# Seven chunks instead of five multiplied on GpSimd, another loading order, and no transposes in the first statistics

### What is the reference?

```
g    = conv(group_norm(x, 32 groups of 2 channels), 2x2 kernel, stride 2)  # one gate per 2x2 block
v, i = top_k(g, 1254)                                    # per image, of 112 x 112 gates
gate = zeros.at[i].add(v), spread back over the 2x2 blocks
out  = x + group_norm(x) * gate                          # x: (16, 224, 224, 64) f32
```

### What does the change do?

Image 0 has chunks 1, 3 and 5 pooled instead of 1 and 3, image 1 chunks 1, 2, 3 and 5 instead of 1, 3 and 5. So eight half-row transposes fall away and eight half rows are squared and summed without one. Rows 8 and 9 of image 1 are loaded among rows 4 to 6. Image 0's statistics hold no transposes of image 1, two transposes follow the pooled part of `combine` instead of four around the statistics, the squares that VectorE did for one half row go to ScalarE, and the search rounds have another distribution of columns, turns and squares. `P_JOBS`, `V_JOBS` and the order of the stores stay.

```diff
--- before.py
+++ after.py
@@ -50,21 +50,19 @@
 
 STORED_IN_PARTS = (1, 2)
 
-SECOND_ROWS = [2, 0, 3, 1, 4, 5, 6, 7, 8, 9, 10]
+SECOND_ROWS = [2, 0, 3, 1, 4, 8, 5, 9, 6, 7, 10]
 FIRST_ROWS = [2, 3, 0, 1, 6, 7, 4, 5, 8, 9, 10, 11, 12, 13]
 
-DVE_SQUARES = [18]
-
-POOLED = [[1, 3], [1, 3, 5]]
+DVE_SQUARES = []
+
+POOLED = [[1, 3, 5], [1, 2, 3, 5]]
 
 ROUNDS_BESIDE_STATISTICS = 3
 
 
-BARE_ROUNDS = [13, 14, 15, 16]
-
-
-COLUMNS_BESIDE = {1: 4, 2: 2, 3: 5, 4: 3, 5: 8, 6: 6, 7: 9, 8: 7, 9: 10, 10: 12, 11: 11, 12: 13}
-SQUARES_BESIDE = [1, 2, 3, 4, 5, 6, 7, 8, 10, 11, 12, 13]
+TURNS_BESIDE = {1: 2, 2: 3, 3: 4, 4: 5, 5: 6, 6: 7, 10: 8, 11: 9, 12: 10, 13: 11}
+COLUMNS_BESIDE = {1: 2, 2: 3, 3: 4, 4: 8, 5: 5, 6: 9, 7: 6, 8: 7, 9: 10, 10: 11, 11: 12, 12: 13}
+SQUARES_BESIDE = {1: 1, 2: 1, 3: 1, 4: 1, 5: 1, 6: 1, 7: 2, 8: 2, 9: 2, 10: 1, 11: 1, 12: 1, 13: 1}
 
 
 def gating_kernel(nc, x, weights, out):
@@ -93,12 +91,19 @@
     FIRST_TURNS = TURNS * len(TURNED[0])
     SECOND_HALF = sum(i == 0 for i, _, _ in POOLED_HALVES)
 
-    POOLED_AT = [slice(p[0], p[-1] + 1, p[1] - p[0]) for p in POOLED]
-    TURNED_AT = [[slice(0, p[-1], 2), slice(p[-1] + 1, CHUNKS)] for p in POOLED]
-    assert all(list(range(CHUNKS))[at] == p for at, p in zip(POOLED_AT, POOLED))
-    assert all(sum((list(range(CHUNKS))[at] for at in ats), []) == t for ats, t in zip(TURNED_AT, TURNED))
+    def slices(chunks):
+
+        at = []
+        for c in chunks:
+            if at and len(at[-1]) == 1 or at and c - at[-1][-1] == at[-1][1] - at[-1][0]:
+                at[-1].append(c)
+            else:
+                at.append([c])
+        return [slice(g[0], g[-1] + 1, g[1] - g[0] if len(g) > 1 else 1) for g in at]
+
+    POOLED_AT, TURNED_AT = ([slices(c) for c in chunks] for chunks in (POOLED, TURNED))
     ALL_TURNS = len(TURN_LIST)
-    EARLY_TURNS = FIRST_TURNS + TURNS
+    EARLY_TURNS = FIRST_TURNS + 2
     PART = BLOCKS * GROUPS
     QUARTER = ROW // 4
     NORM = HEIGHT * WIDTH * (CH // GROUPS)
@@ -276,7 +281,12 @@
 
         def turn_beside(r):
 
-            return None if r in BARE_ROUNDS else EARLY_TURNS + r - 1 - sum(b < r for b in BARE_ROUNDS)
+            return FIRST_TURNS + TURNS_BESIDE[r] if r in TURNS_BESIDE else None
+
+        def squares_beside(r):
+
+            at = SECOND_HALF + sum(n for some, n in SQUARES_BESIDE.items() if some < r)
+            return range(at, at + SQUARES_BESIDE.get(r, 0))
 
         def act_squares(turns):
 
@@ -574,8 +584,8 @@
             for r in range(-1, ROUNDS):
                 if r > 0 and turn_beside(r) is not None:
                     turn_done(turn_beside(r))
-                if r + 2 in SQUARES_BESIDE:
-                    square_pixels(SECOND_HALF + SQUARES_BESIDE.index(r + 2))
+                for n in squares_beside(r + 2):
+                    square_pixels(n)
             copy_parts(len(TURNED_CHUNKS) - 1)
             deviations(1)
             copy_gates()
@@ -728,11 +738,11 @@
             pe.wait_ge(const_step, ALL_CONSTS)
             sums(0)
 
-            row(1, 0)
+            columns(1, 0)
             combine(0, TURNED[0])
-            for side in (0, 1):
-                turn(TURN_LIST.index((1, 1, side)))
-            assert SECOND_HALF + len(SQUARES_BESIDE) == len(POOLED_HALVES)
+            for kk in range(FIRST_TURNS, EARLY_TURNS):
+                turn(kk)
+            assert SECOND_HALF + sum(SQUARES_BESIDE.values()) == len(POOLED_HALVES)
 
             total(0, 0)
             columns(1, 1)
@@ -742,8 +752,8 @@
                     columns(1, COLUMNS_BESIDE[r])
                 if turn_beside(r) is not None:
                     turn(turn_beside(r))
-                if r in SQUARES_BESIDE:
-                    square_columns(SECOND_HALF + SQUARES_BESIDE.index(r))
+                for n in squares_beside(r):
+                    square_columns(n)
 
             total(0, ROUNDS - 3)
             sums(1)
@@ -901,7 +911,7 @@
             def rows(t):
                 return t.rearrange("p (k n) -> p k n", n=BLOCKS)
 
-            def combine(i):
+            def combine(i, beside):
 
 
                 for c in POOLED[i]:
@@ -910,12 +920,14 @@
                     chain(nc.vector.tensor_tensor(part, part, inverse_ps.unsqueeze(1).to_broadcast([P, BLOCKS, GROUPS]), ALU.mult))
                     nc.vector.tensor_reduce(rows(pooled_gates)[:, c], part, AX.X, ALU.add)
 
+                beside()
+
                 dve.wait_ge(combine_done, i + 1)
                 spread_gates = parts[:, (CHUNKS - 1) * PART:CHUNKS * PART]
                 chain(nc.vector.transpose(spread_gates.rearrange("p (n v) -> p n v", v=SQ),
                                           combined_ps[i][:, 0:PART].rearrange("p (n v) -> p n v", v=SQ)))
                 turned_gates = spread_gates.rearrange("p (n v) -> p v n", v=SQ)
-                for some, at, zero in ((rows(pooled_gates), POOLED_AT[i], zeros[:, 0:1]),
+                for some, at, zero in (*((rows(pooled_gates), at, zeros[:, 0:1]) for at in POOLED_AT[i]),
                                        *((turned_gates, at, zeros_ps[:, 0:1]) for at in TURNED_AT[i])):
                     o = rows(gates[i][:, :])[:, at]
                     ins = nc.vector.scalar_tensor_tensor(o, some[:, at], shift[:, 0:1], zero.unsqueeze(2).to_broadcast(list(o.shape)),
@@ -1034,10 +1046,12 @@
                 if kk == 2:
                     dve.wait_ge(w_summed, 1)
                     nc.vector.tensor_copy(w_group, misc_ps[:, 0:GROUPS])
-            statistics(0, nothing, lambda: turn(FIRST_TURNS), lambda: turn(FIRST_TURNS + 1))
-            for kk in range(FIRST_TURNS + 2, FIRST_TURNS + 4):
-                turn(kk)
-            combine(0)
+            def early_turns():
+                for kk in range(FIRST_TURNS, EARLY_TURNS):
+                    turn(kk)
+
+            statistics(0, nothing, nothing, nothing)
+            combine(0, early_turns)
             first_search = search(0)
             next(first_search)
             for r in range(1, ROUNDS - ROUNDS_BESIDE_STATISTICS):
@@ -1049,7 +1063,7 @@
             for _ in first_search:
                 pass
             choose(0)
-            combine(1)
+            combine(1, nothing)
             vector_rows = all_rows()
             for r, _ in enumerate(search(1)):
                 if r >= FIRST_ROUND_WITH_ROWS:
```

### What does the profiler show before the change?

The page is one execution under the profiler, slowest core; times in us unless marked ns, Lnnn a source line. Parts: engine busy times, 40 slices in busy tenths (PEclk is TensorE's granted clock), DMA queues, the critical chain, the costliest instruction groups (busy, mean ns, idle before and its releaser), DMA issues.

```text
span 224.9 us, 2588 instructions; the slowest of 8 cores (219.3 to 224.9 us)
## 1 busy us (share of the span) xinstructions
PE 142.6 (63%) x728; PEld 51.8 (23%) x728; DVE 167.4 (74%) x548; ACT 72.9 (32%) x186; POOL 174.2 (77%) x107
## 2 busy tenths in 40 slices
PE   0099959879679599999927799900739833651000
PEld 0024314333224133333323333200224210110000
DVE  3406134746877977779698989999989999999960
ACT  2064928677434457887600201100101000000000
POOL 4099999700389579989954199999999999999950
PEclk9999997999969889999975855555555555555555
DMA  5999999999999999710000005799899999999997
GB/s 99 236 288 312 324 304 301 309 290 282 259 278 278 260 278 264 201 50 0 3 1 0 0 0 163 213 318 328 270 319 356 290 362 367 362 363 351 340 365 298
DMA packets 8942, 54.43 MB, mean 242 GB/s; under 512 B 992, under 2 KB 1120, under 8 KB 8928
## 3 DMA queue, kind: packets, MB, share of 16 engines
q1 hardware_dynamic: 8784, 54.14, 78.1%
q10 hardware_dynamic: 144, 0.13, 0.5%
HBM read 28.57 MB, written 25.69 MB: 241 GB/s over the span
## 4 chain that ended last, share of the span: by engine, by line
DVE 39%; PE 21%; DMA 16%; SPq 14%; issue 6%; DVEq 0%
DMA xbuf<-x 16%; DVE xbuf L1018 14%; SPq L302 13%; DVE xbuf L1012 7%; DVE picked L931 6%; PE conv_ps L615 5%; PE column_ps L598 5%; PE tables_ps L630 5%; PE conv_ps L699 2%; PE column_ps L699 2%; DVE current L935 1%; DVE tables_ps L911 1%; DVE parts L910 1%; SPq L299 1%; DVE tables_ps L935 1%
## 5 line engine op out<-in xcount | busy, mean ns | idle before, releaser
L408 POOL TENSOR_TENSOR products<-xbuf,w_pixels 128x896 f32<-128x896 f32 x20 | 41.6, 2092 | 28.9 <-DMA xbuf<-x 27.5
L839 DVE STREAM_TRANSPOSE turned<-xbuf 128x896 f32<-128x896 f32 x36 | 38.7, 1096 | 31.8 <-DMA xbuf<-x 28.7
L465 POOL TENSOR_TENSOR xbuf<-xbuf,products 128x896 f32<-128x896 f32 x24 | 44.6, 1873 | 5.8 <-ACT products L545 5.8
L496 ACT ACTIVATE unused<-turned 128x448 bf16<-128x448 f32 x70 | 39.7, 568 | 21.6 <-DVE turned L839 20.5
L472 POOL TENSOR_TENSOR xbuf<-xbuf,products 128x896 f32<-128x896 f32 x24 | 44.6, 1873 | 0.0
L598 PE MATMUL column_ps<-xbuf,share 128*32 128x448 f32 x224 | 29.5, 593 | 17.4 <-DMA xbuf<-x 17.3
L615 PE MATMUL conv_ps<-turned,group_w 128*64 128x224 f32 x288 | 37.4, 392 | 1.7 <-DVE turned L839 1.6
L420 POOL TENSOR_TENSOR products<-products 128x896 f32<-128x896 f32 x15 | 31.4, 2096 | 1.2
L615 PEld LDWEIGHTS conv_ps<-turned,group_w 128*64 128x64 f32 x288 | 19.5, 147 | 28.5 <-issue 13.7
L931 DVE TENSOR_SCALAR_CACHE_REDUCE picked<-gates,current 128x98 bf16<-128x98 f32 x92 | 24.2, 312 | 1.1
L545 ACT ACTIVATE products<-tables_ps 128x448 f32<-128x448 f32 x12 | 6.5, 545 | 54.8 <-PE tables_ps L699 29.5
(11 more groups left out here) (149 smaller groups left out, 143.8 us busy)
## 6 DMA issues: line engine op xcount, KB each, us to landing
xbuf<-x SPq DMA_DIRECT2D x30, 896.0 KB, 35.5
out<-xbuf SPq DMA_DIRECT2D x27, 896.0 KB, 7.4
xbuf<-x SPq DMA_DIRECT2D x1, 448.0 KB
out<-xbuf SPq DMA_DIRECT2D x1, 448.0 KB
xbuf<-x SPq DMA_DIRECT2D x1, 336.0 KB
out<-xbuf SPq DMA_DIRECT2D x1, 336.0 KB
w_pixels<-L_conv_gating_kernel ACTq DMA_DIRECT2D x1, 128.0 KB, 5.8
xbuf<-x SPq DMA_DIRECT2D x1, 112.0 KB
```

Source lines behind the costliest of these rows:

```text
L408: return product(nc.gpsimd.tensor_tensor(pixels(t), x_part, w_pixels[:, second, w].unsqueeze(1).to_broadcast(shape), ALU.mult))
L465: nc.gpsimd.tensor_tensor(v, v, table(u, 0), ALU.mult).then_inc(pool_scaled, 1)
L496: ins = nc.scalar.activation(unused[:, h].rearrange("p (m v) -> p m v", v=SQ), y[:, h], ACT.Square, accum_out=squares[:, h, k:k + 1])
L839: nc.vector.transpose(turned[:, kk % 2 * TURN:(kk % 2 + 1) * TURN], x_row(i, row)[:, side * TURN:(side + 1) * TURN]).then_inc(turn_ready, 1)
```

### What were the times without the change?

| what | value |
|---|---|
| time, median of 3 | 231.32 us (226.53 to 232.17) |
| the profiled execution's own time | 226.57 us |
| its span, slowest core (core 5) | 224.9 us |
| spans of the 8 cores | 219.3 to 224.9 us |
| mean granted TensorE clock of that core | 0.740 |
| busy: POOL, DVE, PE, ACT | 174.2, 167.4, 142.6, 72.9 us |
| chain that ended last | DVE 39%, PE 21%, DMA 16%, queue of SP 14% |

### What did the forecast say?

VectorE, TensorE and landing rows were taken to bound the kernel before, with GpSimd slack; GpSimd's scaling starting 5.8 us late took the profiled execution from 226.6 to 232.4 us, given as 233.0 us, range 229.5 to 238.0.

### Faster or slower?

New time over old: 1.039, so slower.

| what | before | after |
|---|---|---|
| time, median | 230.72 us (226.53 to 232.17) | 236.31 us (234.53 to 243.49) |
| ratio | 1 | 1.039 (95% interval 1.026 to 1.053) |
| profiled execution | 226.57 us | 234.53 us |
| span of its slowest core | 224.9 us (core 5) | 232.8 us (core 7) |
| mean of its eight spans | 222.0 us | 229.9 us |

A forecast was written before the change was run, and what follows sets the result against it.

The forecast's parts named there:

- the account of GpSimd's time: GpSimd from image 0's chunk 5: five gapless chunks from 46.5 to 127.8 us, two spreads, scaling at about 134, ending 223.2.
- the gain that ends in a wait: VectorE: first search 3 us earlier, nearly 2 us given back, then second `combine` waits for GpSimd's last chunk until 127.8 us.
- two more half rows in the search rounds: VectorE's search rounds: two more half rows fall into them and give back nearly 2 us of the earlier start.
- the conversion from the sum to a time: Whole kernel: profiled execution from 226.6 to 232.4 us, stated as 233.0 us because the median lay higher than that execution.
- the sum itself: End of the span: GpSimd's scaling starts 5.8 us late and nothing shortens it, so the span becomes 230.7 us.
- The second search: VectorE's search after the second `combine`: starts about 2.4 us late, having waited for GpSimd's last chunk.
- The end was to follow 7.5 us behind GpSimd's last addition: Stores at the end: they wait for GpSimd's rows in fixed order, so the span ends 7.5 us behind its last addition.
- The way to no slowdown: Stores at the end: VectorE's rows stored early, end follows in 5 us instead of 7.5, time 230.0 us, no slowdown over 2%.

### Why the prediction found the direction and missed the size

**The main cause.** The change gives GpSimd one chunk more than it has time for. Before, it idled 16.2 us between the images on the slowest core; one of the two new chunks fits there, the other puts everything behind it back. The last of its chunks was done 15.8 us later (mean of the cores, by the start of its next step: 109.4 to 125.2 us). Some 9 us of that were slack, and the rest came out at the end: its scaling started 6.4 us later (124.4 to 130.8) and took 88.4 us as before, the second search on VectorE started 6.6 us later, and the spans grew by 7.9 us on average (222.0 to 229.9). Both are behind the same late chunk; which of the two holds the end isn't settled. With 15 us of repeated products on GpSimd added to the old kernel ahead of its last chunk's end, and no other part of the change, the mean span grew by 6.7 us (222.7 to 229.4, from one execution); with GpSimd's 15 us of work for the second image's extra chunk left out of the new kernel, and all else kept, it was 221.8 us beside 222.5 of the old one. With only the first image's extra chunk GpSimd's chunks were done at 111 us, it waited 5.7 us for its table as before, and the mean span was 223.3 us.

**Right: the account of GpSimd's time.** The prediction added five chunks of 16.25 us to the landing of row 10 at 46.5 us and had the last chunk end at 127.8 us; on the slowest core it ended at 126.98. Two spreads later it had the scaling start at 134 us; it started at 132.85. It had the last addition end at 223.2 us; it ended at 221.2. That GpSimd would wait for no row among these chunks held too; what the loading order is worth by itself no run shows. One reading was off: it took the busy time of the scaling, 89.2 us, for its length, which is 88.4, and so had the old kernel's last addition end at 217.4 us instead of 216.56. That cancels in the difference.

**Right: the gain that ends in a wait.** The first search was to start 3 us earlier; its first total came 4.5 us earlier (mean of the cores, 73.4 to 68.9). The prediction let two more half rows in the search rounds give back nearly 2 us of it; they gave back 0.1 us, as the stretch from that total to the chosen gates took 46.1 us before and 46.3 after. The 4.4 us that remained were then lost whole: VectorE waited 4.75 us on the slowest core for the last chunk.

**Wrong: the conversion from the sum to a time.** The sum was 5.8 us on a profiled execution of 226.57 us, 2.6%. But the time given, 233.0 us, stood beside a median of 231.32 us and so forecast a step of 0.7%: of the 4.8 us by which the median lay above that execution it kept only 0.6. The measured ratio is 1.039, and the medians of all executions rose by 5.6 us (230.72 to 236.31), which is close to the sum; the sum on top of the median would have given 237.1 us. A sum drawn from one execution has to be applied as a ratio, or to the median that it is compared with.

**Mis-sized: the sum itself, 5.8 us where the slowest span grew by 7.9.** The start of GpSimd's scaling moved by 4.7 us on the slowest cores and by 6.4 as a mean, so this term was about right. Two others fell short.

- The second search was to start 2.4 us late; it started 5.1 us late on the slowest core (128.57 to 133.71 us). The prediction saw that VectorE waits for the last chunk, and missed that TensorE makes the two tables for GpSimd's scaling ahead of the search's first total, so that it stood still for 10.69 us until GpSimd had spread the statistics, and then made them at a granted clock of 0.50 in 3.32 us instead of 1.77. With these two tables moved behind the first totals VectorE was 3.6 to 5.3 us earlier on three cores and their spans 2.4 us shorter; on the other five GpSimd then waited for its first table, and the mean span was 230.0 us instead of 230.3. So the wait alone isn't what the 7.9 us were lost to, but a part of some 1.5 us may be its own.
- The end was to follow 7.5 us behind GpSimd's last addition. On the slowest core it followed 8.3 us behind it before (224.9 less 216.56) and 11.6 after (232.8 less 221.2); as a mean of the cores 9.2 and 10.8 us. The longer end lies in the stores: the store queue's last wait, for transfers in flight, was 7.0 us before and 8.6 after as a mean of the cores. Why they took longer isn't settled, as no run here changed the stores alone.

**The other side.** The way to no slowdown that the prediction named, an end 5 us instead of 7.5 behind GpSimd's last addition, didn't occur; the distance grew.

**What a chunk trades.** The Trainium skill's "GPSIMD Engine Reference", section "Elementwise — side-by-side cycle accounting", has an addition of two tensors of 2048 elements at 1.96 times VectorE's time. In this case a multiplication of 128x896 in place took GpSimd 1.88 us and VectorE 1.08 us, 1.74 times and so less than the Trainium skill's figure, with VectorE's second operand in another memory (the tiles named `_ps`). What decides the exchange here is not that ratio, though: a chunk costs GpSimd 16.2 us against four transposes of 1.1 us that it saves VectorE, and that is a good bargain only while GpSimd idles.

### What carries over to other kernels?

Idle time of an engine can be spent only where it lies: find the gap, and see whether the new work can start early enough to fall into it. Here one chunk fitted in a gap of 16.2 us and the next one didn't: the first alone cost 0.6 us of mean span, both together 7.6. Before work is moved to an engine that has a long stage of its own behind it, add that stage up to the end of the span; here 15.8 us of delay met some 9 us of slack, and the 6.4 us that remained came out as 7.9 us of span. And look at what stands behind the late engine in the programs of the others: here an instruction of TensorE that waited for it held up the next search too.

### What did the runs show of the hardware?

The cores of one execution load at visibly different speeds: in the kernel before, the first statistics, which wait for image 0's last row, started between 54.0 and 62.9 us, with nothing different in the program. So the slowest core of an execution wanders, and the time with it (227.2 to 232.6 us in the nine executions of that kernel beside the experiments that the ratios use), while the mean of the eight spans stayed within 221.9 to 223.7 us. Differences of 1% could be read from those means where the ratio of the times had an interval of several per cent.

TensorE made the same two tables with the same four matmuls in 1.77 us at a granted clock of 1.00 before, right behind other work, and in 3.32 us at 0.50 after the change, when it had stood still for 8.8 to 14.8 us; so on each of the eight cores. A wait thus cost more than its own length.
